# Three gelu buffers in place of two in a diffusion-style transformer kernel

## The edit

`hf` gets three buffers of 512 elements per partition in place of two of 576, part `f` uses buffer `f % 3`, and the gelu of part `f` waits for the low half of part `f - 3`, where it waited for that of part `f - 2`. So part 2 no longer waits for a low half, part 3 waits for that of part 0 and part 4 for that of part 1. The PSUM banks that the gelus read stay two. The order of work on every engine is as before. `xf2`, the modulated input of the MLP, and a staging buffer of the weights share the memory of `hf`, as before.

```diff
-        hf = sb("hf", [P, 2, F // 2])
+        hf = sb("hf", [P, 3, 2 * T])
...
-                        pool.tensor_scalar(hh[:, 2 * f:2 * f + m, :].rearrange("p m c -> p (m c)"), hf[:, f % 2, 0:m * T],
+                        pool.tensor_scalar(hh[:, 2 * f:2 * f + m, :].rearrange("p m c -> p (m c)"), hf[:, f % 3, 0:m * T],
...
-                        if f >= 2:
-                            wait(act, "m_hl", n, f - 1)
+                        if f >= 3:
+                            wait(act, "m_hl", n, f - 2)
                         c = T * min(2, FM - 2 * f)
-                        act.activation(hf[:, f % 2, 0:c], MBANK[f % 2][:, 0:c], ACT.Gelu if rot else ACT.Gelu_apprx_tanh).then_inc(s["m_hf"], 1)
+                        act.activation(hf[:, f % 3, 0:c], MBANK[f % 2][:, 0:c], ACT.Gelu if rot else ACT.Gelu_apprx_tanh).then_inc(s["m_hf"], 1)
...
-                        dve.tensor_tensor(hl[:, 2 * f:2 * f + m, :].rearrange("p m c -> p (m c)"), hf[:, f % 2, 0:m * T],
+                        dve.tensor_tensor(hl[:, 2 * f:2 * f + m, :].rearrange("p m c -> p (m c)"), hf[:, f % 3, 0:m * T],
```

## What the kernel has to compute

```python
xn = ln(x) * (1 + sc_msa) + sh_msa
q, k, v = split(xn @ w_qkv + b_qkv)              # 16 heads of 18
x = x + g_msa * (softmax(q @ k.T * 18**-0.5) @ v @ w_proj + b_proj)
xn2 = ln(x) * (1 + sc_mlp) + sh_mlp
h = gelu(xn2 @ w1 + b1)                          # 288 -> 1152
x = x + g_mlp * (h @ w2 + b2)                    # 1152 -> 288
# after layer 3:
z = x @ U;  x = x + (z @ R - z) @ U.T            # U 288x64, R 64x64 for each sequence
```

## The kernel as it stood

| | |
|---|---|
| time, median of 3 runs | 4719.23 us (4718.61 to 4722.79) |
| the profiled execution's own time | 4721.21 us |
| its span in the profile | 4719.5 us |
| TensorE matmul busy | 4216.9 us (89%) |
| VectorE busy | 3654.6 us (77%) |
| ScalarE busy | 2294.8 us (49%) |
| GpSimd busy | 1094.4 us (23%) |
| mean granted TensorE clock | 0.952 of full speed |
| gelu on ScalarE (L578), 480 of them | 266.1 us busy, 793.7 us idle before them, 595.8 us of it ended by VectorE's `hl` (L863) |

### Profiler output for the unedited kernel

The page is one execution under the profiler, slowest core; times in us unless marked ns, Lnnn a source line. Parts: engine busy times, 40 slices in busy tenths (PEclk is TensorE's granted clock), DMA queues, the critical chain, the costliest instruction groups (busy, mean ns, idle before and its releaser), DMA issues. The chain is left out here.

```text
span 4719.5 us, 124565 instructions
## 1 busy us (share of the span) xinstructions
PE 4216.9 (89%) x46073; PEld 3571.5 (76%) x46073; DVE 3654.6 (77%) x7659; ACT 2294.8 (49%) x3894; POOL 1094.4 (23%) x2045
## 2 busy tenths in 40 slices
PE   6753899999999985999999999966999999999998
PEld 4543788888888874888888888855777777777776
DVE  5665888888888864777777777757888888888884
ACT  1212555555555543555555555524555555454553
POOL 1001222222222221222222222212222222222211
PEclk8576999999999997999999999988999999999999
DMA  3001111011111011011111111011110101011010
GB/s 77 21 0 51 31 31 30 26 30 30 30 30 30 28 34 51 25 30 30 30 30 27 30 30 30 25 50 31 25 27 24 30 20 30 20 30 27 24 24 19
DMA packets 122231, 141.59 MB, mean 30 GB/s; under 512 B 14447, under 2 KB 117781, under 8 KB 122113
## 3 DMA queue, kind: packets, MB, share of 16 engines
q1 hardware_dynamic: 121968, 139.75, 11.3%
q10 hardware_dynamic: 144, 0.22, 0.0%
HBM read 110.87 MB, written 29.06 MB: 30 GB/s over the span
## 5 line engine op out<-in xcount | busy, mean ns | idle before, releaser
L872 DVE TENSOR_REDUCE mx<-S 128x4 f32<-128x1024 f32 x768 | 902.7, 1217 | 190.6 <-PE S L1108 187.8
L630 ACT ACTIVATE pT<-S 128x1024 f32<-128x1024 f32 x768 | 745.2, 1023 | 362.3 <-PE S L1136 358.2
L578 ACT ACTIVATE hf<-M 128x512 f32<-128x512 f32 (+1 forms) x480 | 266.1, 554 | 793.7 <-DVE hl L863 595.8
L507 POOL TENSOR_SCALAR hh<-hf 128x512 fp32r<-128x512 f32 (+1 forms) x480 | 287.0, 603 | 965.7 <-ACT hf L578 944.3
L1136 PE MATMUL S<-qT,kT 32*128 32x256 f32 x9216 | 427.1, 296 | 65.5 <-ACT pT L630 62.7
L1149 PE MATMUL A<-pT,V 128*32 128x256 f32 x6144 | 416.1, 389 | 26.6 <-ACT pT L630 26.6
L1136 PEld LDWEIGHTS S<-qT,kT 32*128 32x128 f32 x9216 | 330.2, 186 | 138.7 <-ACT pT L630 90.0
L1188 PE MATMUL M<-xh,w_hi 128*128 128x256 f32 x1728 | 364.4, 292 | 3.5 <-POOL xh L483 3.5
L1227 PE MATMUL M<-w_lo,hh 128*128 128x288 f32 x1728 | 351.3, 304 | 0.0
L1188 PE MATMUL M<-xh,w_lo 128*128 128x256 f32 x1728 | 344.6, 280 | 0.0
L1188 PE MATMUL M<-xl,w_hi 128*128 128x256 f32 x1728 | 341.6, 281 | 1.1 <-DVE xm L795 1.1
(11 more groups left out here) (231 smaller groups left out, 9792.9 us busy)
## 6 DMA issues: line engine op xcount, KB each, us to landing
mid<-xbo SPq DMA_DIRECT2D x64, 288.0 KB, 4.0
xld<-mid SPq DMA_DIRECT2D x64, 288.0 KB, 3.1
xa<-mid SPq DMA_DIRECT2D x64, 288.0 KB, 3.6
gA<-gates SPq DMA_DIRECT2D x96, 144.0 KB, 3.3
gM<-gates SPq DMA_DIRECT2D x96, 144.0 KB, 3.6
xld<-in_x_dram SPq DMA_DIRECT2D x32, 288.0 KB, 3.8
xa<-in_x_dram SPq DMA_DIRECT2D x32, 288.0 KB, 3.5
out_dram<-xbo SPq DMA_DIRECT2D x32, 288.0 KB, 2.2
```

The lines of the kernel that those rows point to most:

```text
L507: pool.tensor_scalar(hh[:, 2 * f:2 * f + m, :].rearrange("p m c -> p (m c)"), hf[:, f % 2, 0:m * T], 1.0, 0.0, ALU.mult, ALU.add).then_inc ...
L578: act.activation(hf[:, f % 2, 0:c], MBANK[f % 2][:, 0:c], ACT.Gelu if rot else ACT.Gelu_apprx_tanh).then_inc(s["m_hf"], 1)
L630: act.activation(pT[:, g % 2, 2 * h:2 * h + 2, :], S[:, 2 * h:2 * h + 2, :], ACT.Exp, scale=float(HD) ** -0.5).then_inc(s["a_ex"], 1)
L872: dve.tensor_reduce(mx[:, p, :, :], S[:, r:r + 2, :].rearrange("p a (t k) -> p a t k", t=NT), AX.X, ALU.max).then_inc(s["a_mx"], 1)
```

## A guess before measuring

The prediction took TensorE to bound the kernel, with short waits. From 4719.2 us it took off about 3 us for the third layer's slots and 1 us for the layers' starts and ends: 4715 us, range 4704 to 4722.

## Timing with the edit

New time over old: 0.9982, so close to no change.

The changed kernel took 4711.6 us (median of 17 runs, 4705.67 to 4716.02), the kernel before 4719.23 us (17 runs, 4713.23 to 4725.8). The ratio is 0.9982, 95% interval 0.9974 to 0.9989: 8.5 us less by the ratio, 5 to 12 us by its interval. The profiled spans are 4719.5 and 4709.8 us, 9.7 us apart.

A forecast was written before the change was run, and what follows sets the result against it.

The forecast's parts named there:

- Only the third layer can gain in its slots: TensorE waits for a gelu only there; in the first two layers it waits 0.90 us per slot for L919, gaining nothing.
- The 0.62 us wait at the turn: Third layer, residual's turn: the wait goes, mostly returning at the first qkv product behind L919; 0.11 us per slot, about 3 us.
- The 22 us at the second product: Third layer: 22.2 us of TensorE waits stay, the fifth gelu standing on ScalarE behind two copies of the turned residual.
- The starts and ends of the layers: The few less full slots at the start and end of each layer may give another 1 us.
- The rival, that VectorE's chain up to L919 gets shorter too: GpSimd's copies no longer beside VectorE's operations: all 18.2 us at the turn saved, about 4698 us; chance of over 0.2% faster 0.18.

## Review

### Why the prediction was right, and where one term was too small

The prediction was a small gain, 4715 us (4704 to 4722); the kernel took 4711.6 us. The main cause of the outcome: 130 us less idle time of ScalarE became about 3 us over the slots of the third layer, because TensorE's next work waits for a read of VectorE that the change does not move, and nothing in the slots of the first two layers; some 5 us more came from one slot at the end of the third layer, in which TensorE's clock was at half speed for some 12 us before and for some 2 us after. Only 0.8 us of this second part is shown to be the waits' doing.

- *Only the third layer can gain in its slots.* Right. The slots of the first two layers stayed at 40.29 and 40.31 us. With the new waits in the third layer alone the kernel took 4712.26 us against 4722.32 us, with a slot of 45.97 us there. With the new waits in the first two layers alone the usual slot of every layer kept its length in the profile, and the kernel still took 4717.01 us against the same 4722.32 us: times so close also move by the ends of the layers and by the clock, and only the lengths of the slots show this step.
- *The 0.62 us wait at the turn goes, and most of it comes back at the qkv product, since its bank is read by VectorE (L919).* Right, to the hundredth. The product started 0.05 us after that read ended, the profile put a wait of 0.33 us in front of it, and the slot shrank from 46.07 to 45.97 us, where 0.11 us had been forecast: 2.7 us in 29 slots. That this read is the limit is shown by moving it: one VectorE operation taken from in front of it made each slot of the third layer 0.59 us shorter and the kernel 4669.5 us.
- *The 22 us at the second product stay, as the last gelu stands behind the copies of the turned residual.* Right: 23.0 us.
- *The starts and ends of the layers give about 1 us.* This term was too small: between the two profiles they gave 7.0 us. The last full slot of the third layer went from 48.55 to 43.85 us, the rest of the edges gave about 2 us more. In that slot there is no qkv product behind the turn, so nothing gives the 0.7 us of the turn's wait back: with that wait put back the slot took 44.61 us, 0.76 us more. The larger part is the clock. Before, TensorE had waits of 0.71, 0.68 and 0.74 us close together, was busy 1.04 of the 3.1 us around the turn, and its clock fell to 0.50 of full speed for 10 us. The kernel after was busy 1.67 of the 3.1 us, and its clock was 1.00 there; it fell some 11 us behind the turn, 2 us before the slot's end, where before it fell some 2 us behind the turn. The Trainium skill, "TensorE: Matmul & The Clock Gate", section "What's actually happening", says that a hardware block sets the clock by how busy TensorE has recently been, with two states, 1.2 and 2.4 GHz. The granted clock of this trace, 0.50 or 1.00, agrees with the two states; the next point has two profiles that part behind the same waits.
- *How far the waits cause that gain.* With the old waits in the whole third layer the last slot and all behind it took 128 to 130 us in three profiles of three kernels; with the new waits in its body, in its end or in both they took 123 to 124 us in four others. But with the old waits put back only where no next sequence follows, the last slot had the same three waits, of the same lengths at the same distances, and the same 1.04 of 3.1 us of busy time, and its clock stayed at 1.00 until 2 us before its end. And a kernel with the third layer unchanged had four runs of ten at 4709 to 4712 us, the other six at 4717 to 4725 us. So the clock at this place is easily tipped, the old waits in the whole layer went with the longer low clock in every profile, and why it fell or stayed in a given run was not settled. Of the 8.5 us about 3 us are shown to be the waits' own work, the 0.1 us per slot, and 0.8 us more the wait of the last slot; the rest is the clock and the edges, and only associated with the waits.
- *The rival, that VectorE's chain up to L919 gets shorter too.* It did not happen: GpSimd's copies had fallen beside an operation behind the read at L919, not ahead of it (below), and the slots of the first two layers kept their length.

### What to carry to other kernels

Idle time on an engine that is not the bottleneck is worth only what it passes on: follow the bottleneck engine past the wait that goes to its next dependency, and compare when that is ready; the difference, here 0.1 of 0.6 us, is the gain. Once a buffer has freed one engine, look for the operation that now ends last in front of the bottleneck; here one line moved behind it was worth some 42 us on top of the 8.5. And price the last slots of a pipeline apart from its body: they lack the work that hides or repays a wait, and a few short waits close together there can go with a clock at half speed, in one kernel and not in another that has the same waits, and that made one slot at the edge worth more than a tenth of a microsecond in each of thirty.

### What the runs showed of the hardware

A VectorE addition of two operands from SBUF slows when GpSimd copies from SBUF beside it. Before, in the third layer (GpSimd's copy at 4024.05, the addition of the residual on VectorE at 4024.21, and the same operation again with nothing beside it):

```profile
4024.05 0.62 POOL L507 TENSOR_SCALAR hh<-hf 128x512 fp32r<-128x512 f32 x1 [2.35 <-ACT hf L578]
4024.21 0.76 DVE L921 TENSOR_TENSOR x<-x,xa 128x288 f32<-128x288 f32 x1
...
4025.93 0.46 DVE L921 TENSOR_TENSOR x<-x,xa 128x288 f32<-128x288 f32 x1
```

After the change the copy runs earlier (4017.36), and the addition takes 0.46 us both times; the first of them:

```profile
4020.50 0.46 DVE L921 TENSOR_TENSOR x<-x,xa 128x288 f32<-128x288 f32 x1
```

Over the kernel this group (L921, 192 operations) fell from 115.3 to 88.1 us busy. It stands behind L919 on VectorE, and the slots of the first two layers kept their length. Beside a multiplication with one operand in PSUM no such effect shows: L919 took its usual 0.45 us in the first layer after the change with GpSimd's copy beside it.

```profile
1223.07 0.45 DVE L919 TENSOR_TENSOR x<-A,gA 128x288 f32<-128x288 f32 x1
1223.18 0.40 POOL L507 TENSOR_SCALAR hh<-hf 128x256 fp32r<-128x256 f32 x1 [2.15 <-ACT hf L578]
```

The Trainium skill, "SBUF — State Buffer", section "Who interferes with whom", says that a VectorE instruction with two SBUF inputs contends with a GpSimd instruction that reads SBUF, and one with at most one such input, outside the two-port modes, does not; the 0.76 against 0.46 us and the unchanged 0.45 us agree.
